# Filler rows that name different nodes, a node stage with two matrices in one product, and one-hots built tile by tile

**Profile.** One profiled execution on the slowest core, in us unless ns is written; L12 is line 12 of the kernel. 1 busy time (PEld: TensorE's weight loads), 2 busy tenths in 40 slices (PEclk: granted clock), 3 DMA queues, 4 the chain that ended last, 5 costly groups with the idle time before them and its releaser, 6 DMA issues.

```text
span 14898.2 us, 185002 instructions
## 1 busy us (share of the span) xinstructions
PE 5807.8 (39%) x42845; PEld 4768.0 (32%) x42846; DVE 6383.8 (43%) x23835; ACT 2071.4 (14%) x8809; POOL 10148.9 (68%) x10600
## 2 busy tenths in 40 slices
PE   7100002556645111111621111167888884444442
PEld 2000002333334000001521111147877774444442
DVE  9201113667765000001721111136777775666666
ACT  0000000000002111111100000015666662000000
POOL 4777777777773777776067777706777773777774
PEclk9655555768865555555555555559999996555555
DMA  4444448111214112111311111134555555333334
GB/s 109 126 126 139 126 141 73 52 50 52 52 51 63 47 46 46 46 46 46 108 23 20 20 20 20 19 51 118 131 129 129 129 128 96 80 80 80 80 80 80
DMA packets 1400759, 1138.69 MB, mean 76 GB/s; under 512 B 445658, under 2 KB 1261153, under 8 KB 1400001
## 3 DMA queue, kind: packets, MB, share of 16 engines
q0 software_dynamic: 335264, 554.74, 17.2%
q1 hardware_dynamic: 1049351, 567.53, 16.3%
q10 hardware_dynamic: 15778, 12.82, 0.3%
HBM read 871.70 MB, written 262.57 MB: 76 GB/s over the span
## 4 chain that ended last, share of the span: by engine, by line
POOL 55%; issue 19%; PE 4%; DVE 4%; DMA 2%; ACT 1%; DVEq 0%; SPq 0%; ACTq 0%; POOLq 0%
POOL work L796 33%; POOL rows_b L811 11%; POOL work L823 11%; DVE work L1843 2%; PE ps L1285 0%; PE ps L1284 0%; DMA work<-h_tab,pay_a 0%; PE ps L1283 0%; DMA work<-edges_a 0%; DVE work L1811 0%; PE ps L1240 0%; DMA work<-q_tab,pay_a 0%; DVE work L1757 0%; PE ps L1208 0%; PE ps L1324 0%
## 5 line engine op out<-in xcount | busy, mean ns | idle before, releaser
L796 POOL DMA_INDIRECT work<-q_tab,pay_a x1760 | 1700.4, 966 | 923.1 <-issue 531.2
L796 POOL DMA_INDIRECT work<-h_tab,pay_a x1760 | 1670.2, 949 | 735.6 <-issue 534.9
L796 POOL DMA_INDIRECT work<-in_x_dram,pay_a x1760 | 1716.1, 975 | 545.2 <-issue 535.8
L811 POOL DMA_INDIRECT rows_b<-work,big x1760 | 1686.5, 958 | 540.1 <-issue 536.1
L823 POOL DMA_INDIRECT work<-z_tab,work x1760 | 1662.9, 945 | 539.3 <-issue 536.1
L764 POOL DMA_INDIRECT edges_a<-work x1660 | 1626.8, 980 | 566.1 <-issue 507.5
L1581 DVE TENSOR_TENSOR big<-big,ps 128x128 f32 (+1 forms) x5280 | 1501.5, 284 | 961.6 <-PE ps L1106 562.3
L1824 DVE TENSOR_SCALAR work<-work,iota_p 128x512 bf16<-128x512 bf16 (+1 forms) x1320 | 563.2, 427 | 2370.1 <-PE ps L1219 1926.1
L1397 PE MATMUL ps<-work 128*128 128x129 f32 x3520 | 917.2, 442 | 1243.2 <-DVE work L1573 1241.2
L1106 PE MATMUL ps<-work 128*128 128x128 f32 x3520 | 751.1, 380 | 1406.4 <-DMA work<-in_x_dram,pay_a 1072.6
L1397 PEld LDWEIGHTS ps<-work 128*128 128x128 f32 x3520 | 788.2, 329 | 1279.8 <-DVE big L1581 1166.7
(11 more groups left out here) (334 smaller groups left out, 12431.8 us busy)
## 6 DMA issues: line engine op xcount, KB each, us to landing
work<-lo_rows SPq DMA_DIRECT2D x1320, 128.0 KB
work<-edges_a SPq DMA_DIRECT2D x440, 256.0 KB
work<-in_edge_attr_dram SPq DMA_DIRECT2D x166, 640.0 KB, 5.0
rows_b<-work SPq DMA_DIRECT2D x80, 550.0 KB, 7.3
work<-rows_b SPq DMA_DIRECT2D x110, 400.0 KB, 3.2
work<-in_x_dram,pay_a POOLq DMA_INDIRECT x1760
rows_b<-work,big POOLq DMA_INDIRECT x1760
work<-z_tab,work POOLq DMA_INDIRECT x1760
```

The costliest lines, as they stand in the source:

```text
L796: pool.indirect_dma_start(out=ring[:, at:at + width], out_offset=None, in_=table, in_offset=bass.IndirectOffsetOnAxis(ap=pay[:, e, 1:2], a ...
L811: pool.indirect_dma_start(out=rows_b, out_offset=bass.IndirectOffsetOnAxis(ap=pos_b[:, s * G + j:s * G + j + 1], axis=0), in_=message[:, k ...
```

**Old kernel.**

| what | value |
|---|---|
| profiled execution | 14900.13 us, span 14898.2 us |
| chain that ended last | POOL 55%, issue 19%, PE 4%, DVE 4%, DMA 2% |
| gathers of the MLP, 10200 to 12250 us | 1616 in 2050 us, TensorE clock 1.00, DMA share 0.51 at 129 GB/s |
| DVE's waits there | 321.9 us ahead of L1824, 172.2 us for L1369, over 404 groups |
| gathers of the attention, 12543 to 14690 us | 1712 in 2147 us, DMA share 0.38 at 80 GB/s |
| its end, 14690 to 14780 us | 48 gathers, DMA share 0.86 at 45 GB/s |
| end of the weighted sum, 4568 to 4610 us | 18 gathers, DMA share 0.92 at 40 GB/s |
| node stage ahead of the MLP, 9796 to 10090 us | 294 us, PE busy 237.6 us, TensorE clock 0.50 |
| one step of it on the chain | PE lines L1283, L1284 and L1285: 0.43, 0.72 and 0.72 us a block |

**Reference program.**

```python
x = layernorm(x + L0(x, src, dst, edge_weight))            # weighted sum of x[dst] into src, two dense branches
x = layernorm(x + L1(x, src, dst))                         # two GIN layers: sum of x[src] into dst, two small matrices
x = layernorm(x + L2(x, edge_index, edge_attr_128))        # edge MLP, below
x = layernorm(x + L3(x, edge_index_t))                     # attention over the edges of each src

# L2
row, col = edge_index
h = concat([x[row], x[col], edge_attr]) @ W + b            # W is 384 x 128
h = (h - mean(h)) * rsqrt(var(h) + 1e-5) * gamma + beta
out = segment_sum(relu(h), row)
```

**Patch.** Filler rows of both edge lists get node numbers of their own (`iota`) in place of 0. In the node stage ahead of the MLP, one product of 256 columns replaces two of 128, and the bias goes in first, for two blocks at a time, as a bf16 product whose three rows sum to the fp32 bias. In the MLP pass, the one-hot of a group is built by four instructions in place of one.

```diff
-        b2c = sb("b2c", [1, D])
+        b2c = sb("b2c", [P, D])
+        bias2 = sb("bias2", [P, D], BF16)
+        wc_flat = wc[:, :, :].rearrange("p n f -> p (n f)")
...
+        fill_i = fill_a.bitcast(I32)
         fill_b = take((FILL_B, ROW_B), BF16)
...
-            (b2c[:, :], t["L2_gnn_b"].rearrange("(o f) -> o f", o=1)),
+            (b2c[:, :], t["L2_gnn_b"].partition_broadcast(P)),
...
             pool.memset(fill_a[:, :, D:D + 1], -1.0).then_inc(s_fillsrc, 1)
             pool.memset(fill_b[:, :, H3:H3 + 1], -1.0).then_inc(s_fillsrc, 1)
+            pool.iota(fill_i[:, :, D + 1], pattern=[[1, FILL_A]], base=0, channel_multiplier=FILL_A).then_inc(s_fillsrc, 1)
+            pool.iota(fill_b[:, :, H3 + 1], pattern=[[1, FILL_B]], base=0, channel_multiplier=0, allow_small_or_imprecise_dtypes=True).then_inc(s_fillsrc, 1)
+            pool.iota(fill_b[:, :, H3 + 2], pattern=[[0, FILL_B]], base=0, channel_multiplier=1, allow_small_or_imprecise_dtypes=True).then_inc(s_fillsrc, 1)
...
-                                pe.matmul(res[:, at:at + D], lhsT=feat, rhs=wc[:, 0, :], start=True, stop=False)
-                                pe.matmul(res[:, at:at + D], lhsT=ones[0:1, :], rhs=b2c[:, :], start=False, stop=True)
-                                m = pe.matmul(res[:, at + D:at + 2 * D], lhsT=feat, rhs=wc[:, 1, :], start=True, stop=True)
+                                if j % 2 == 0:
+                                    w = min(2, BSTEP - j)
+                                    pe.matmul(res[:, at:at + w * 2 * D].rearrange("p (b f) -> p b f", f=2 * D)[:, :, 0:D], lhsT=ones_h[:, :],
+                                              rhs=bias2[:, :].unsqueeze(1).to_broadcast([P, w, D]), start=True, stop=False, skip_group_check=True)
+                                m = pe.matmul(res[:, at:at + 2 * D], lhsT=feat, rhs=wc_flat[:, 0:2 * D], start=False, stop=True, skip_group_check=True)
...
             run_steps(pe, TILES // CHUNK, 10, 0, gather_sum)
             gin_pe(1)
+            pe.wait_ge(own.bias, 3)
             node_pe(n2, 2)
...
             dve.scalar_tensor_tensor(out=bias0[:, :], in0=bias_part[2], scalar=bias_sel[:, 2:3], in1=bias_part[0], op0=ALU.mult, op1=ALU.add).then_inc(own.bias, 1)
+            dve.wait_ge(own.bias, 2)
+            part2, rest2 = [b[:, 0:D] for b in bias_part], bias_rest[:, 0:D]
+            c(dve.tensor_copy(part2[0], b2c[:, :]))
...
+            dve.scalar_tensor_tensor(out=bias2[:, :], in0=part2[2], scalar=bias_sel[:, 2:3], in1=part2[0], op0=ALU.mult, op1=ALU.add).then_inc(own.bias, 1)
...
                 if live(g, GROUPS):
-                    plain_onehot(p, kk, pst[:, kk, :, 0:1], onehot)
+                    for j in range(G):
+                        ins = dve.tensor_scalar(onehot[:, kk % 4, j], iota[:, :], pst[:, kk, j, 0:1], None, ALU.is_equal)
+                    ins.then_inc(p.oh, 1)
```

More of the change, by code:

```diff
@@ L398, in gnn_program @@
         fill_a = take((FILL_A, EROW))
+        fill_i = fill_a.bitcast(I32)
         fill_b = take((FILL_B, ROW_B), BF16)
+        assert P * FILL_A <= N and FILL_B * P <= N
         row_of = take((NB, P), BF16)
@@ L637, in _ @@
                 sp.dma_start(dst_ap, src_ap).then_inc(s_win, 16)
-            sp.wait_ge(s_fillsrc, 4)
+            sp.wait_ge(s_fillsrc, 7)
             for c in range(COLS, TILES, FILL_A):
@@ L751, in _ @@
             pool.wait_ge(ranks.ranked, 1)
-            pool.wait_ge(s_fillsrc, 4)
+            pool.wait_ge(s_fillsrc, 7)
             pool.wait_ge(s_fill, FILLED)
@@ L1494, in _ @@
             prep.post(dve.tensor_reduce(small[:, 0:3], wc[:, :, :], mybir.AxisListType.X, ALU.add))
-            prep(dve.tensor_reduce(small[0:1, 3:4], b2c[:, :], mybir.AxisListType.X, ALU.add))
+            prep(dve.tensor_reduce(small[:, 3:4], b2c[:, :], mybir.AxisListType.X, ALU.add))
             prep(dve.tensor_scalar(small[:, 4:7], small[:, 0:3], 1.0 / D, None, ALU.mult))
-            prep(dve.tensor_scalar(small[0:1, 7:8], small[0:1, 3:4], 1.0 / D, None, ALU.mult))
+            prep(dve.tensor_scalar(small[:, 7:8], small[:, 3:4], 1.0 / D, None, ALU.mult))
             for n in range(3):
                 dve.tensor_scalar(wc[:, n, :], wc[:, n, :], small[:, 4 + n:5 + n], None, ALU.subtract)
-            prep(dve.tensor_scalar(b2c[:, :], b2c[:, :], small[0:1, 7:8], None, ALU.subtract))
+            prep(dve.tensor_scalar(b2c[:, :], b2c[:, :], small[:, 7:8], None, ALU.subtract))
             dve.wait_ge(s_prep_mm, 2)
@@ L1532, in _ @@
             dve.scalar_tensor_tensor(out=bias0[:, :], in0=bias_part[2], scalar=bias_sel[:, 2:3], in1=bias_part[0], op0=ALU.mult, op1=ALU.add).then_inc(own.bias, 1)
+            dve.wait_ge(own.bias, 2)
+            part2, rest2 = [b[:, 0:D] for b in bias_part], bias_rest[:, 0:D]
+            c(dve.tensor_copy(part2[0], b2c[:, :]))
+            c(dve.tensor_tensor(rest2, b2c[:, :], part2[0], ALU.subtract))
+            c(dve.tensor_copy(part2[1], rest2))
+            c(dve.tensor_tensor(rest2, rest2, part2[1], ALU.subtract))
+            c(dve.tensor_copy(part2[2], rest2))
+            c(dve.tensor_scalar(part2[0], part2[0], bias_sel[:, 0:1], None, ALU.mult))
+            c(dve.scalar_tensor_tensor(out=part2[0], in0=part2[1], scalar=bias_sel[:, 1:2], in1=part2[0], op0=ALU.mult, op1=ALU.add))
+            dve.scalar_tensor_tensor(out=bias2[:, :], in0=part2[2], scalar=bias_sel[:, 2:3], in1=part2[0], op0=ALU.mult, op1=ALU.add).then_inc(own.bias, 1)
             for s in range(NSTEPS):
```

**Estimate beforehand.** The prediction took every edge pass as bound by GpSimd's gather issue, with gains at pass ends and one node stage off GpSimd: 14888 - 150 (ends and short waits) - 65 (node stage) + 20 (one-hots) = 14693 us, range 14630 to 14780.

**Outcome.** Faster: a run takes 1.6% less time than it did.

The changed kernel takes 14656.12 us (median of four runs, 14653.83 to 14659.78) against 14892.81 us (14885.27 to 14909.19) for the kernel before beside it: a ratio of 0.984, 95% interval 0.9823 to 0.9857, 237 us less. The forecast was 14693 us, range 14630 to 14780.

The account below looks back on a forecast made before the run.

Parts of the forecast that it names:

- Ends of the passes: Ends of the gather passes: with different filler nodes the waits for last transfers fall to about 3 us each, roughly 135 us saved.
- the stalls ahead of the waits: Stalls of 9 to 15 us on the chain ahead of three end waits, counted within the roughly 135 us saved.
- short DMA waits inside the passes: Inside the gather passes, different filler nodes were to save about 15 us more.
- Node stage: Stage ahead of the MLP: merged product and bias save about 0.65 us a block over 98 blocks, some 65 us, all on the chain.
- the price of a block: Node stage: product of twice the columns 0.9 to 1.15 us a block, bias 0.1 to 0.15, about 0.65 us less.
- the lower bound of the sizing: Node stage: low end of the forecast block price, 0.9 us for the product and 0.1 for the bias.
- One-hots: MLP pass: four small one-hots add 0.45 to 0.7 us of DVE work a group; most fits in waits, 20 us charged.
- the untouched rate: All edge passes: GpSimd issues one gather about every 1.25 us, and the change doesn't touch that rate.
- The way to end slower: MLP becomes bound by DVE, all 0.7 us of 440 groups land: +306 us, about 14980 us; slower by over 0.2%: 0.03.

**Why the prediction was right in its sum and wrong in its terms.**

The main cause of the gain is two changes on the chain, of about the same size. With the filler rows alone the kernel took 117 us less, with the node stage alone 105 us, with the one-hots alone 38 us; together 237 us. (The three add up to 260; the first two are known to some 25 us either way and the third to 14, and what the one-hots are worth depends on how many gathers would have been lengthened without them.) The forecast of 14693 us had the first two right in mechanism and the third wrong in sign. That 14656 us lies in its range is in part luck: the ends of the passes were counted 33 us too high, the node stage 40 us and the one-hots 58 us too low.

**Ends of the passes: the mechanism was right.** The prediction said that filler rows which all read node 0 cost several times a normal row, and that the wait behind each pass would fall to about 3 us. The waits of 22.9, 24.1, 46.7 and 27.7 us became 2.2 to 3.5 us, and a packet of the last gathers takes 0.15 us in place of 0.73. With all filler rows on node 6000 in place of node 0 the kernel took 14909.56 us beside 14914.61, with waits of 23.7, 24.2, 31.2 and 26.4 us: what costs is that one row is read over and over, for the two rows tried.

**Its size was set too high, by the stalls ahead of the waits.** The prediction counted 150 us, with stalls of 9 to 15 us ahead of three of the waits and 15 us of short DMA waits inside the passes; it measured 117. The step that failed is the price of these stalls. The chain went through a DMA there, but GpSimd did not stop: around the three stalls no two gathers started more than 1.8 us apart, and in the attention's last stretch they kept their pace of 1.25 us. That pass, first to last gather, takes 2205.8 us after and took 2205.3 before. The stretches behind the four passes alone got 106.5 us shorter with the filler changed, about what the four end waits lost (111 us). Inside the passes only the weighted sum got shorter, by 6.8 us, which is not clear of its scatter: it took 2244.5 and 2244.9 us in the two kernels with different filler nodes, and 2246.8 to 2251.2 us in the five without.

**Node stage: 65 us forecast, 105 measured.** The step that failed is the price of a block: one product of 256 columns plus the bias was put at 1.0 to 1.3 us, at 0.65 us less (the middle of that range would be 0.72 less, some 70 us). On the chain it is 0.86 + 0.13 = 0.98 us at the half clock, 0.89 us less, so 87 us over 98 blocks. That is just below the lower bound of the sizing: the products stand one behind the other with 0.86 us each, twice the 0.43 us of the fastest old product, and no weight load stands between them on the chain. Most of the rest of the 109 us by which the stretch between the two gather passes got shorter goes with the clock: the stage ran at a granted 0.50 (1.2 GHz) throughout, and after the change at a mean of 0.67, a mix of 1.2 and 2.4 GHz. With the stage alone changed it shows the same 0.67. An instruction of the new product takes 634 ns in the median where 1.2 GHz was granted and 379 where 2.4 GHz was. In the sum of the 14 steps the replaced products took 188.7 us from first to last and their successors take 82.0. At the half clock throughout these would take 14 x (7 x 0.86 + 0.88) = 97 us, an estimate from the rows of one step, so some 15 us come with the clock here. The prediction kept the clock as it was.

**One-hots: a cost of 20 us forecast, a gain of 38 measured.** The prediction said that the change doesn't touch the rate at which GpSimd issues gathers, and looked only at DVE's account, 0.45 to 0.7 us more work a group against 1.2 us of waits. DVE's work did grow, by 0.20 us, and its waits shrank. The step that failed is the untouched rate: GpSimd's pace sets this pass, and the one-hots change it. In the kernel before, the mean gather took 966 ns here against 949 in the attention, with a median of 944 in both. Where the excess over the median comes from can be read from the starts and ends. The one-hot of 685 ns reads two tensors from SBUF. All 57 gathers that started 0.03 to 0.52 us behind its start ended 0.81 to 0.82 us after its end: they took 0.98 to 1.47 us, 20.7 us over the median in all, of 38.9 us in the pass. Another 15.1 us stand in 172 gathers that ended 0.80 to 0.83 us after the instruction that scales beta and adds it, which reads two tensors from SBUF too. The product with gamma, 659 ns long but with one of its two inputs in PSUM, lengthened none of the 309 gathers that started while it ran (957 ns at most).

Four small instructions leave little to wait for. In the kernel after the excess is 11.7 us, of which the small one-hots have 0.5 us and the instruction with beta 8.4 us. With four small instructions that still read two tensors the kernel took 20 us less and not 38, at 962 ns a gather, but there too the one-hots had only 2.7 us of the excess, and the instruction with beta, unchanged, 24.6 us. So the shorter instruction is what took the long waits away; that the kind with one tensor gains more by itself is not shown.

The Trainium skill has a rule that bears on this, on the page SBUF — State Buffer, section "Who interferes with whom": a DVE instruction with two SBUF inputs contends with a GpSimd instruction that reads SBUF, and whichever comes second is blocked until the first ends. The trace agrees where the gather comes second, with the 57 gathers that ended a fixed 0.81 to 0.82 us after the one-hot. Where the gather came first it shows hardly a wait: beside 381 such gathers the one-hots took 685 ns in the mean and 719 at most. Two inputs are not the whole condition here either: 139 gathers of the attention ended 0.80 to 0.83 us after a one-hot that reads one tensor, 7.0 us over the median in all.

**The way to end slower** was DVE becoming the bound of the MLP, at about 14980 us. It didn't come near: DVE's wait for TensorE ahead of the one-hot that it builds turned is still 0.52 us a group.

**What to carry to other kernels.**

Padding rows of a gather should name different rows: a read of a row that is read over and over took 0.73 us a packet here against 0.15 in the attention, and 0.65 against 0.06 in the GIN sum, and a pass that ends on padding pays that in its last wait, where nothing covers it. A DMA on the chain inside a pass is no loss by itself: look whether the engine that sets the pace stopped. Where one engine's pace sets a pass, look at what lengthens its own instructions (mean against median, which instruction ran when the long ones started, and a fixed distance between the two ends) before charging another engine for extra work. On a chain that runs through one engine step by step, price a merged instruction at the rate of the fastest piece that it replaces: here 0.43 us for 128 columns became 0.86 us for 256.

**What the runs showed that was not expected.**

The granted clock of the node stage rose, though TensorE had less to do there: it was 0.50 throughout the old stage of 294 us with 237.6 us of products, and goes back and forth between 0.50 and 1.00 in the new one of 185 us with 122.0 us, at a mean of 0.67. The stage changed alone shows the same. Which of the replaced products matters for this (the bias product of one row was one in three of the old ones) was not run and stays open.

The three instructions that fill in node numbers changed the time of GpSimd's scatters, thousands of instructions later: in all three kernels that have them the scatter into edges_a takes 968 ns in the mean and the one into rows_b 969; in those without them 980 or 981 and 958 or 959. The two cancel, -19 and +19 us, and the page after shows both:

```profile
L818 POOL DMA_INDIRECT rows_b<-work,big x1760 | 1705.9, 969 | 540.2 <-issue 536.2
...
L771 POOL DMA_INDIRECT edges_a<-work x1660 | 1607.2, 968 | 567.0 <-issue 508.6
```

Why was not looked into.
